# Router logits by four fp32 band products, and another order of GpSimd's work, in a decoder layer with a mixture of experts

**Trace summary.** The page is one execution under the profiler, slowest core; times in us unless marked ns, Lnnn a source line. Parts: engine busy times, 40 slices in busy tenths (PEclk is TensorE's granted clock), DMA queues, the critical chain, the costliest instruction groups (busy, mean ns, idle before and its releaser), DMA issues. The chain is left out here.

```text
span 1194.2 us, 24084 instructions
## 1 busy us (share of the span) xinstructions
PE 1012.0 (85%) x7352; PEld 824.8 (69%) x7352; DVE 836.4 (70%) x3280; ACT 657.0 (55%) x2251; POOL 506.4 (42%) x641
## 2 busy tenths in 40 slices
PE   5999998999899899999999988637786859799870
PEld 4788887787677787777878777525575747687650
DVE  6667668778768868777877876854565747568782
ACT  2566676676676676676667668613432434344442
POOL 6300102514422630650451454474547855656762
PEclk9999999999999999999999999867887989899995
DMA  6001001112210320211110021312122222326664
GB/s 193 12 12 37 28 10 54 45 54 28 55 41 15 55 81 15 58 45 46 55 46 28 20 71 63 98 40 62 60 67 54 72 67 67 77 80 218 201 194 127
DMA packets 74275, 79.19 MB, mean 66 GB/s; under 512 B 23772, under 2 KB 62849, under 8 KB 74154
## 3 DMA queue, kind: packets, MB, share of 16 engines
q1 hardware_dynamic: 64458, 57.06, 16.4%
q0 software_dynamic: 9696, 20.61, 5.8%
HBM read 58.62 MB, written 19.02 MB: 65 GB/s over the span
## 5 line engine op out<-in xcount | busy, mean ns | idle before, releaser
L1633 PE MATMUL proj_bank<-wx 128*128 128x512 f32 x768 | 214.0, 414 | 15.9 <-ACT big L837 12.4
L851 ACT ACTIVATE big<-big,neg_max 128x128 f32<-128x128 f32 x512 | 198.6, 392 | 29.2 <-DVE neg_max L1118 28.7
L1633 PEld LDWEIGHTS proj_bank<-wx 128*128 128x128 f32 x768 | 135.8, 190 | 55.6 <-ACT big L837 15.8
L830 ACT ACTIVATE big<-proj_bank 128x512 f32<-128x512 f32 x128 | 76.2, 595 | 146.9 <-PE proj_bank L1633 146.4
L692 POOL TENSOR_SCALAR_AFFINE_SELECT early<-early 128x512 f32<-128x512 f32 x32 | 21.3, 665 | 247.2 <-ACT early L887 247.0
L765 POOL DMA_INDIRECT pair_out<-big,output_of x78 | 82.4, 1057 | 99.0 <-ACT big L1001 91.3
L1138 DVE COPY big<-prob_bank 128x512 f32<-128x512 f32 x128 | 87.8, 686 | 49.0 <-PE prob_bank L1669 48.5
L1114 DVE CUSTOM_DVE_ANT_0 big<-score_bank,mask 128x128 f32<-128x128 f32 x512 | 117.5, 284 | 3.1 <-issue 2.7
L1645 PE MATMUL proj_bank<-wx 128*128 128x256 f32 x726 | 112.2, 290 | 2.8 <-ACT big L830 2.8
L983 ACT ACTIVATE eT_hi<-score_bank 128x256 fp32r<-128x256 f32 x78 | 29.8, 382 | 152.1 <-PE score_bank L1857 151.6
L1669 PE MATMUL prob_bank<-ident,big 128*128 128x128 f32 x512 | 79.8, 279 | 29.3 <-DVE oT_lo L1074 28.1
(11 more groups left out here) (277 smaller groups left out, 2399.3 us busy)
## 6 DMA issues: line engine op xcount, KB each, us to landing
early<-maxima SPq DMA_DIRECT2D x32, 256.0 KB
early<-pair_out SPq DMA_DIRECT2D x16, 512.0 KB, 7.2
big<-in_x_dram SPq DMA_DIRECT2D x8, 512.0 KB
x_res<-in_x_dram SPq DMA_DIRECT2D x8, 512.0 KB, 3.6
x_res<-in_ctx_dram SPq DMA_DIRECT2D x8, 512.0 KB, 3.6
early<-in_ctx_dram SPq DMA_DIRECT2D x32, 128.0 KB, 2.7
y_rows<-early SPq DMA_DIRECT2D x8, 512.0 KB, 3.1
early<-y_rows SPq DMA_DIRECT2D x8, 512.0 KB, 5.8
```

The source lines that it names most:

```text
L851: act.activation(probs[:, k, h, :], probs[:, k, h, :], ACT.Exp, bias=neg_max[:, k, h:h + 1], scale=ATT_SCALE, accum_out=row_sum[:, k, h:h ...
L1633: last = pe.matmul(proj_bank[:], w[q][:, c, col:col + P], xT_[:, c, :], start=(k == 0), stop=(k == 3 * KC - 1))
```

**Starting point.**

- median of 3 runs: 1200.63 us (1198.64 to 1201.36)
- profiled execution: 1196.22 us, span 1194.2 us
- busy, TensorE: 1012.0 us, 85%
- busy, VectorE: 836.4 us, 70%
- busy, ScalarE: 657.0 us, 55%
- busy, GpSimd: 506.4 us, 42%
- TensorE busy, 200 to 300 us: 95.8 of 100 us
- TensorE and VectorE busy, 740 to 780 us: 26.4 and 35.3 of 40 us
- TensorE busy, 780 to 820 us: 19.2 of 40 us, granted clock 0.67 and 0.64
- TensorE busy, 900 to 950 us: 36.6 of 50 us

**Computes.**

```python
x = layernorm(x + attn(x, wq, wkv, wo, bo))
x = layernorm(x + xattn(x, ctx, ctx, w_igate, b_igate, w_fgate, b_fgate, ln_weight))
# feed-forward of the experts
logits = flat @ router_weight.T + router_bias          # 4096 x 8
scores = softmax(logits); vals, idx = top_k(scores, 2) # two experts a token
gu = einsum('th,ehf->tef', flat, gate_up_proj) + gate_up_bias
act = (clip(up, -7, 7) + 1) * gate * sigmoid(1.702 * gate)   # gate cut at 7
down = einsum('tei,eih->teh', act, down_proj) + down_bias
x = layernorm(x + sum over the two chosen of down * score)
```

**Modification.** The router's logits are computed from unsplit fp32 operands: four products (two halves of the tokens by two halves of the width) into four bands of 8 rows, 32 apart; a second product with a 0/1 matrix adds the bands of a half and turns them. VectorE's two subtractions per group are gone. The low parts of experts 6 and 7 are made by VectorE, in slots 125 and 128 (before by GpSimd, in slots 126 and 129). The pairs are scattered in steps 9 and 10 of a group, behind the mask of step 9 (before in steps 10 and 11, ahead of the mask of step 11). The lists of the first part are turned and taken in slot 129 with fewer waits and a PSUM bank of their own, and the first five fetches stand ahead of slot 130. Two slots fewer follow the last attention slot. The loop of loads and stores at the end is written in another way with the same order for the two row buffers that the kernel has.

```diff
-ALL_SLOTS = SLOTS + START + 29
+ALL_SLOTS = SLOTS + START + 27
-EXPERT_SLOTS = (... (5, 124), (6, 126), (7, 129))
+EXPERT_SLOTS = (... (5, 124), (6, 125), (7, 128))
+LATE_EXPERTS = 2
+TAKE_SLOT = SLOTS + 1
-LIST_STEP = 49
+LIST_STEP = FIRST_BLOCK[1] - 6        # 55 - 6
...
 def load_lists(p):                    # GpSimd
     if p == 0:
-        pool.wait_ge(S["oT_done"], SLOTS - GS)
+        pool.wait_ge(S["xT_done"], GROUPS)
 def fetch(i):
     if i == 0:
-        pool.wait_ge(S["ew_ready"], 2 * E)
+        pool.wait_ge(S["scores_done"], SLOTS - GS)
+        pool.wait_ge(S["last_ew_ready"], 2 * (LATE_EXPERTS - 1))
 def slot(n):
-    if k in (10, 11) and is_group(j - 1):
-        list_pairs(j - 1, k - 10)
     if k in (9, 11, 13, 15) and is_group(j):
         mask_decays(j, (k - 9) // 2)
+    if k in (9, 10) and is_group(j - 1):
+        list_pairs(j - 1, k - 9)
 for n in range(ALL_SLOTS):
+    if n == FIRST_STEP_SLOT:
+        for f in range(FETCH):
+            fetch(f)
     slot(n)
-    for e, m in EXPERT_SLOTS:
+    for e, m in EXPERT_SLOTS[:-LATE_EXPERTS]:
...
 def transposed_y2(j, c):              # ScalarE
-    act.activation(yT_hi[:, c, :], log_bank[:], ACT.Copy).then_inc(S["yT_hi_ready"], 1)
+    act.activation(yT[:, c, :], log_bank[:], ACT.Copy).then_inc(S["yT_out"], 1)
 def take_logit_rows(j):
-    act.activation(by_row[0:E, :], log_bank[0:E, :], ACT.Copy)
+    act.activation(by_row[:, 0:2 * P], log_bank[:, 0:2 * P], ACT.Copy)
...
-def lower_y2(j, c):                   # VectorE
-    dve.tensor_tensor(yT_lo[:, c, :], log_bank[:], yT_hi[:, c, :].bitcast(F32), ALU.subtract)
+def lower_expert(e):
+    dve.wait_ge(S["ew_hi_ready"], 2 * e + 1)
+    dve.tensor_tensor(lo[:, 0:split], raw[:, 0:split], hi[:, 0:split].bitcast(F32), ALU.subtract)
+    dve.wait_ge(S["ew_hi_ready"], 2 * e + 2)
+    dve.tensor_tensor(lo[:, split:], raw[:, split:], hi[:, split:].bitcast(F32), ALU.subtract)
+        if n == TAKE_SLOT:
+            take_lists(0)
+        for e, m in EXPERT_SLOTS[-LATE_EXPERTS:]:
+            if n == m:
+                lower_expert(e)
...
 def logit_rows(j):                    # TensorE
-    for w, yT in ((r_hi, yT_hi), (r_lo, yT_hi), (r_hi, yT_lo)):
+    for h in range(2):
         for c in range(KC):
-            last = pe.matmul(log_bank[0:E, :], w[:, c, :], yT[:, c, :], start=(k == 0), stop=(k == 3 * KC - 1))
+            first = BAND * (KC * h + c)
+            last = pe.matmul(log_bank[first:first + E, 0:half], r_T[:, c, :],
+                             yT[:, c, h * half:(h + 1) * half], start=True, stop=True)
-def transpose_logits(j):
+def turn_logits(j):
     for s in range(GS):
-        last = pe.transpose(logits_ps[:, s, :], by_row[0:E, s * P:(s + 1) * P], ident[0:E, 0:E])
+        h, t = divmod(s, 2)
+        last = pe.matmul(logits_ps[:, s, :], by_row[:, t * P:(t + 1) * P], half_band[:, h, :], start=True, stop=True)
 def transpose_lists(p):
     if p == 0:
-        pe.wait_ge(S["masked_done"], QH * SLOTS)
+        pe.wait_ge(S["v_out"], SLOTS)
```

More of the change, by code:

```diff
@@ L67 @@
 TBLOCKS = sum(TABLE_BLOCKS)
-EXPERT_SLOTS = ((0, 66), (1, 82), (2, 113), (3, 117), (4, 120), (5, 124), (6, 126), (7, 129))
+EXPERT_SLOTS = ((0, 66), (1, 82), (2, 113), (3, 117), (4, 120), (5, 124), (6, 125), (7, 128))
+LATE_EXPERTS = 2
 FIRST_STEP_SLOT = 130
@@ L203, in layers @@
         oT_lo = sb("oT_lo", [P, OC, P], F32R)
-        yT_hi = sb("yT_hi", [P, KC, GT], F32R)
-        yT_lo = sb("yT_lo", [P, KC, GT], F32R)
+        yT = sb("yT", [P, KC, GT])
         eT_hi = sb("eT_hi", [P, 3, DM], F32R)
@@ L208, in layers @@
         bias_rows = sb("bias_rows", [P, 2 * FI + DM], F32R)
-        r_hi = sb("r_hi", [P, KC, E], F32R)
-        r_lo = sb("r_lo", [P, KC, E], F32R)
+        r_T = sb("r_T", [P, KC, E])
         bo_all = sb("bo_all", [P, DM])
@@ L232, in layers @@
         gate_w = sb("gate_w", [P, 2 * KC, 2 * MH])
+        half_band = sb("half_band", [P, KC, E])
         band = sb("band", [P, E])
@@ L338, in listing @@
         def listing(p):
-            at_ = (4096, 7168)[p]
+            at_ = (7680, 7168)[p]
             return big[:, at_:at_ + 2 * P].rearrange("p (r k) -> p r k", k=2)
         def passed_grid(p):
-            at_ = (big, 4608) if p == 0 else (early, 6160)
+            at_ = (big, 7936) if p == 0 else (early, 6160)
             return at_[0][:, at_[1]:at_[1] + PBLOCKS[p] * E].rearrange("p (b e) -> p b e", e=E)
@@ L377, in layers @@
         rows_bank, act_bank = score_bank
-        lists_ps = act_bank
+        lists_ps = (proj_bank, act_bank)
         names = """soft_step lists_taken blocks_named clipped sum_step setup_loaded e_scale l_scale a_scale head_norm_step denom_step head_step scan_step gate_step bias_step route_step wo_loaded bo_loaded x_loaded xres_loaded consts w_hi_ready w_ready later_w_ready wo_hi_ready
@@ L390, in layers @@
             h_ready h_mv_ready h_sum_ready
-            l_stats_ready l_mv_ready y2_ready y2_stored yT_done yT_hi_ready yT_lo_ready
+            l_stats_ready l_mv_ready y2_ready y2_stored yT_done yT_out
             logit_rows_done logit_rows_out logits_done logits_ready shifted chosen_b_ready
@@ L395, in layers @@
             list_step source_i_ready listing_loaded lists_done
-            ew_hi_ready ew_ready
+            ew_hi_ready ew_ready last_ew_ready
             x_done x_hi_ready x_lo_ready up_done tanh_ready glu_ready act_ready
@@ L593, in store @@
                 sp.dma_start(rows_of(out, g), sums(g)[0]).then_inc(y_stored[g % NY], 16)
-            for g in range(GROUPS):
+            late = PARTS[1][0]
+            for g in range(late + NR):
                 load_y2(g)
-                if g < PARTS[1][0]:
+                if g < late:
                     load_pairs(g)
@@ L600, in _ @@
                     store(g - NR)
-            for g in range(PARTS[1][0], GROUPS):
+            for g in range(late, late + NR):
                 load_pairs(g)
-            for g in range(GROUPS - NR, GROUPS):
+            for g in range(late + NR, GROUPS):
+                load_y2(g)
+                load_pairs(g)
+            for g in range(late, GROUPS):
                 store(g)
@@ L650, in constants @@
                 pool.memset(ones_to[:], 1.0).then_inc(S["consts"], 1)
-                pool.memset(band[:], 0.0).then_inc(S["consts"], 1)
+                pool.memset(half_band[:], 0.0).then_inc(S["consts"], 1)
                 pool.memset(before[:], 0.0).then_inc(S["consts"], 1)
@@ L672, in constants @@
                 for k in range(P // BAND):
-                    pool.affine_select(out=band[:], in_=band[:], compare_op=ALU.not_equal, fill=1.0, base=-BAND * k,
+                    part = half_band[:, k // KC, :]
+                    pool.affine_select(out=part, in_=part, compare_op=ALU.not_equal, fill=1.0, base=-BAND * k,
                                        pattern=[[-1, E]], channel_multiplier=1).then_inc(S["consts"], 1)
                     pool.wait_ge(S["consts"], 19 + k)
+                pool.tensor_tensor(band[:], half_band[:, 0, :], half_band[:, 1, :], ALU.add).then_inc(S["consts"], 1)
                 pool.iota(start_i[:], [[1, E]], base=0, channel_multiplier=0).then_inc(S["number_ready"], 1)
@@ L809, in _ @@
                 for i in steps_after(n):
-                    if i == 0:
-                        for f in range(FETCH):
-                            fetch(f)
                     step(i)
@@ L903, in transposed_y2 @@
                 act.wait_ge(S["yT_done"], KC * j + c + 1)
-                act.activation(yT_hi[:, c, :], log_bank[:], ACT.Copy).then_inc(S["yT_hi_ready"], 1)
+                act.activation(yT[:, c, :], log_bank[:], ACT.Copy).then_inc(S["yT_out"], 1)
             def take_logit_rows(j):
                 act.wait_ge(S["logit_rows_done"], j + 1)
-                act.activation(by_row[0:E, :], log_bank[0:E, :], ACT.Copy).then_inc(S["logit_rows_out"], 1)
+                act.activation(by_row[:, 0:2 * P], log_bank[:, 0:2 * P], ACT.Copy).then_inc(S["logit_rows_out"], 1)
             def router_exp(j):
@@ L917, in take_setup @@
                     .then_inc(S["setup_out"], 1)
-                act.activation(r_hi[:].rearrange("p c e -> p (c e)"), small_bank[:, 128:128 + KC * E], ACT.Copy)\
+                act.activation(r_T[:].rearrange("p c e -> p (c e)"), small_bank[:, 128:128 + KC * E], ACT.Copy)\
                     .then_inc(S["setup_out"], 1)
@@ L1140, in constants @@
             def constants():
-                dve.wait_ge(S["consts"], 22)
+                dve.wait_ge(S["consts"], 23)
                 dve.wait_ge(S["number_ready"], 6)
@@ L1156, in gate_weights @@
                 dve.tensor_tensor(gate_w[:, KC:2 * KC, :], gate_T[:, KC:2 * KC, :], gate_T[:, 2 * KC:3 * KC, :], ALU.add)\
-                    .then_inc(S["gate_w_ready"], 1)
-                dve.tensor_tensor(r_lo[:].rearrange("p c e -> p (c e)"), small_bank[:, 128:128 + KC * E],
-                                  r_hi[:].rearrange("p c e -> p (c e)").bitcast(F32), ALU.subtract)\
```

(58 more changed lines are left out.)

**Outcome.** Run time went down by 0.67%.

The changed kernel took 1192.45 us (median of 4 runs, 1192.12 to 1192.81) against 1200.99 us of the kernel before (4 runs, 1198.64 to 1202.19) on the same chip: ratio 0.9933, 95% interval 0.9917 to 0.9949. A second comparison on another chip, told among the experiments, gave 1191.4 against 1197.0 us: 0.9952 (0.9930 to 0.9974). So the change is worth 5.6 to 8.5 us. Most of what lies between the two comparisons is in the kernel before (1200.99 and 1197.0 us). One run of the kernel before, among those beside the experiments, was slow (1317.9 us at a granted clock of 0.73) and is left out of the ratios.

The account below looks back on a forecast made before the run. TensorE was taken to bound the attention groups, chains through other engines what follows the last attention slots. Gains of 5 + 2 + 2.5 + 3.5 = 13 us gave 1187.6, stated as 1188.5 us for possible other waits, range 1180 to 1196.5.

Parts of the forecast that it names:

- Six groups lie in the bound stretch: 5 us: Router logits in TensorE-bound attention groups: shorter fp32 products save 0.95 us a group, 5.7 us of which 5 counted.
- In the two late groups the shorter path is worth about 2 us.: Router logits of the two late groups: two VectorE subtractions per group go, about 2 us together.
- The switch, 2.5 us: Switch to the experts: lowering on VectorE and earlier lists let the first row fetch follow GpSimd's head norm; 2.5 us.
- The scatters, 3.5 us: Group 7: four scatters move into GpSimd's 4.01 us idle time before the store, ahead of the next mask; 3.5 us gained.
- 5 + 2 + 2.5 + 3.5 = 13: Sum of gains from attention-group logits, late-group logits, the switch and the scatters: 13 us, so 1187.6, stated as 1188.5.
- The way to slower: Logits' bands don't overlap, costing 3 us; VectorE's lowerings add 4 us; scatters' gap only moves: 1207 us; slower, chance 0.06.

Follow-up runs that it names:

- 161 slots: The changed kernel with its two removed slots put back, so the second part's lists are read two slots behind the last scatters: 1185.5 us, ratio 0.9915.

**Why the prediction was right, and where it missed.**

The prediction was 1188.5 us, 12.1 us faster, in a range of 1180 to 1196.5; measured were 1192.45 us and 8.5 us, and 5.6 us in a second comparison. The direction is right, and each of the four gains that it named shows in the traces. It left out two costs: a new wait of about 6 us, and the second product of the logits, a little under 3 us over the six attention groups. A gain that it put at 2 us was 7, and the one that it put at 3.5 us for the scatters came mostly by another way than the one it gave.

- **The main cause of the outcome.** By landmarks in the traces, steps 7 to 14 (the products of the experts among which the router's logits of group 6 are made) are 4.7 us shorter (37.1 to 32.4), steps 14 to 38 3.5 us (119.0 to 115.5), the switch from attention to the experts 2.3 us, and the six slots ahead of it 1.1 us. The attention groups give a little under 3 us. Behind step 38 6.3 us are lost again (149.6 to 155.8 up to step 77). There GpSimd stands 6.42 us (2.75 before) at the read of the second list, until the last scatter has landed, with the fetches of rows behind it; six steps take 35.2 us where they took 29.4. With two slots put back, and nothing else changed, the wait is 0.33 us and the kernel takes 1185.5 us instead of 1191.4, each beside 1197.0 of the kernel before. Of the gains in steps 7 to 38 the new logits make nearly all: alone, with every engine in the old order, they give 4.6 and 2.8 us there. The new order alone, with the old logits, made the kernel no faster (1198.55 beside 1197.0 us).
- **"Six groups lie in the bound stretch: 5 us" from the logits.** The first product was sized right: 1.47 us became 0.55 us (forecast about 0.5), by half the columns in four bands that overlap. The sum has no term for the second product, which adds the bands and turns them: it holds TensorE for 0.80 us where the old turn took 0.34. That leaves 0.46 us of 0.92 a group, and the attention slots around it shortened by 0.3 to 0.5 us a group, a little under 3 us and not 5. The Trainium skill, "TensorE: Matmul & The Clock Gate", "Why this matters for your kernels", says that outputs at PSUM partitions 32 apart land in distinct column groups and run concurrently. The trace agrees: the eight records of these products last about 0.38 us each, start in two sets of four within 0.02 us of one another, and are over in 0.62 us.
- **"In the two late groups the shorter path is worth about 2 us."** Mis-sized: the logits alone gave 7.4 us there. In steps 7 to 11 every kernel with the new logits took 21.4 to 21.7 us, and both without them 27.0. Of these 5.4 us only 1.9 are a wait of 0.70 us that is gone and the shorter products; the rest goes with the granted clock, which is 1.00 in two stretches where it was 0.73 and 0.78. Whether the missing wait or the shorter products keeps it up is not shown. In group 7, steps 28 to 32 fell from 27.5 to 26.0 us, and the next six steps gave 1.6 us back.
- **The switch, 2.5 us.** Right in size (2.3 us from slot 126 to the first step), and incomplete in cause. The prediction counted VectorE's 2 us an expert as a price. With the two low parts back on GpSimd the kernel took 3.8 us more. While GpSimd does this work VectorE can stand too: before, VectorE's subtraction of 128x8 at 773.19 us lasted 2.96 us (0.13 in the changed kernel), to the end of GpSimd's subtractions at 776.1. So VectorE pays 1.2 + 0.7 us for the work of expert 6 and is spared 2.8 us; slots 124 to 126 are 0.7 us shorter.
- **The scatters, 3.5 us.** The idle time was filled as forecast: mask to mask on GpSimd fell from 22.4 to 18.5 us, TensorE's waits behind the mask from 10.1 to 4.3 us. But that was worth only 0.7 to 1.0 us up to step 38, as other waits took its place. With the scatters put back, and 161 slots in both, the kernel took 3.3 us more than with them early, near the forecast; by the traces 0.7 us of it lie ahead of step 38 and 3.5 us behind it, where the early scatters have landed before the list is read. So the size was met by luck, and how much of it the changed kernel keeps, with its wait of 6.42 us at that read, was not tried.
- **The step that failed: the sum.** "5 + 2 + 2.5 + 3.5 = 13" has no term for the second product of the logits and none for the two slots fewer; 0.9 us were set aside for a part being met by another wait. The read of the second list stands in the last slot; with one slot taken from between it and the last scatters, GpSimd reaches it with nothing to do, and as it works off its list in order the fetches stand too. The row that told it was in the trace of before: the same read already waited 2.75 us for the last scatter, with four transfers in between.
- **The way to slower** (bands that don't overlap, VectorE's extra work on the chain) did not happen: the bands overlap, and VectorE's chain in slots 124 to 126 got 0.7 us shorter, not 4 us longer.

**What to carry to other kernels.**

Before an engine's in-order list is shortened, look for operations in it that wait for an earlier one of the same list to land, and keep as many independent transfers between the two as the landing takes; here six of them turned 6.4 us of waiting into 0.3. Where a product is split in two, price both: the first gave 0.92 us a group and the second took 0.46 us of it back. The same change next to a wait gave more than twice the wait and the product time that it took away, 4.6 us against 1.9, where the granted clock was higher too. A wait that is removed is worth what the stretch behind it shows, and not its own length: 5.8 us less of waiting behind the mask gave 1 us or less. And when one part of a change undoes another, the total hides both: the order alone measured 1.5 us slower than before (an interval that reaches no change), and the same order with two slots back 11.5 us faster with the new logits.

**What the runs showed of the hardware.**

- VectorE operations of 128x8 and 128x55 elements, 0.13 and 0.44 us in the changed kernel, lasted 2.96 and 4.47 us while GpSimd ran fp32 subtractions of 128x1024 and 128x512, and ended within 0.8 us of their end. The Trainium skill, "SBUF — State Buffer", "Summary: rules for kernel authors", says that of VectorE and GpSimd the second to issue is fully blocked if VectorE is in its two-port mode or has two SBUF inputs while GpSimd reads SBUF. The first operation has two inputs and started 0.64 us behind GpSimd's, and agrees. The second has one tensor input, so it could fall under the rule by its port mode alone, which the trace doesn't tell, and by the records it started 0.17 us ahead of GpSimd's; why it was held is open.
- An indirect scatter of 128 pairs took GpSimd 1.27 us from one to the next, but the table could be read only 7.4 us after the last was issued (1010.35 to 1017.72 us), with no transfer between the two; with the old logits in the same order it was 8.3 us. With four transfers between them it was 8.8 us in the kernel before and 9.9 us with the new logits alone.
- The second product of the logits, eight records of 8 columns each, one behind the other, held TensorE for 0.80 us, more than the first, eight records of 256 columns in four bands, which held it for 0.55 us.
- The same instructions took 705.4 and 702.3 us from slot 0 to 120 in two executions, with waits of 2.6 to 4.3 us whose releaser the profile calls remote. A single profile can't settle a difference of 3 us in this kernel; the landmarks behind these stalls repeat within 0.2 us.
